# A tree-routed phase of a decoder: earlier row steps, and unpaced scatters and gathers

**Trace summary.** The page is one execution under the profiler, slowest core; times in us unless marked ns, Lnnn a source line. Parts: engine busy times, 40 slices in busy tenths (PEclk is TensorE's granted clock), DMA queues, the critical chain, the costliest instruction groups (busy, mean ns, idle before and its releaser), DMA issues. The chain is left out here.

```text
span 2369.6 us, 39518 instructions
## 1 busy us (share of the span) xinstructions
PE 1769.4 (75%) x14484; PEld 1210.5 (51%) x14484; DVE 1337.0 (56%) x3646; ACT 1099.5 (46%) x2273; POOL 746.5 (32%) x718
## 2 busy tenths in 40 slices
PE   3888552999875996756999386887788868843994
PEld 1555432445443664633799263555545535533774
DVE  3897587512134774643333365886369969853223
ACT  4675531333334776722344143774257657610441
POOL 1223201351353321155155101340133232165453
PEclk9888885899986998877999687899979979955997
DMA  4111361126514202112276200000000010011224
GB/s 158 83 83 82 97 239 45 47 86 168 160 48 151 98 2 59 28 39 89 82 234 213 78 1 19 28 28 10 3 1 2 2 37 28 11 49 60 63 79 137
DMA packets 145170, 173.18 MB, mean 73 GB/s; under 512 B 21073, under 2 KB 120593, under 8 KB 144049
## 3 DMA queue, kind: packets, MB, share of 16 engines
q1 hardware_dynamic: 125252, 129.09, 17.5%
q0 software_dynamic: 13248, 28.21, 3.5%
q10 hardware_dynamic: 6480, 13.37, 1.5%
HBM read 126.84 MB, written 79.05 MB: 87 GB/s over the span
## 5 line engine op out<-in xcount | busy, mean ns | idle before, releaser
L1151 PE MATMUL a_AV<-a_vx,a_pT 128*64 128x18 f32 (+1 forms) x3072 | 114.1, 223 | 33.7 <-DVE a_two L821 15.3
L1013 ACT ACTIVATE a_e<-a_e 128x512 f32<-128x512 f32 x192 | 110.2, 622 | 60.6 <-DVE a_e L843 60.4
L1151 PEld LDWEIGHTS a_AV<-a_vx,a_pT 128*64 128x64 f32 x3072 | 105.0, 145 | 62.7 <-issue 28.9
L1138 PE MATMUL a_TP<-ident,a_e 128*128 128x128 f32 x768 | 106.7, 282 | 19.3 <-ACT a_e L1013 18.8
L1018 ACT COPY a_pT<-a_TP 128x512 f32<-128x512 f32 x192 | 103.2, 588 | 38.2 <-PE a_TP L1138 38.1
L843 DVE TENSOR_TENSOR a_e<-a_S,a_mx 128x1024 f32<-128x1024 f32 x96 | 117.3, 1222 | 2.9
L1138 PEld LDWEIGHTS a_TP<-ident,a_e 128*128 128x128 f32 x768 | 87.9, 144 | 58.6 <-ACT a_e L1013 48.3
L1127 PE MATMUL a_S<-a_kbd,a_qT 64*64 64x512 f32 x768 | 115.1, 675 | 0.9 <-issue 0.6
L3614 POOL DMA_INDIRECT f_back<-f_ys,f_row x78 | 74.7, 957 | 115.1 <-DVE f_ys L3703 103.2
L840 DVE TENSOR_REDUCE a_mx<-a_S 128x16 f32<-128x1024 f32 x66 | 80.8, 1225 | 42.6 <-PE a_S L1127 41.4
L3753 ACT ACTIVATE f_h<-f_H,f_wt 128x256 f32<-128x256 f32 x156 | 65.9, 473 | 83.6 <-PE f_H L3829 83.6
(11 more groups left out here) (544 smaller groups left out, 4686.4 us busy)
## 6 DMA issues: line engine op xcount, KB each, us to landing
f_wt<-in_f_ew SPq DMA_DIRECT2D x39, 584.0 KB
f_slots<-in_blank SPq DMA_DIRECT2D x1, 18576.0 KB
f_wt<-in_f_leaf SPq DMA_DIRECT2D x94, 98.0 KB, 2.1
f_xs<-f_slots SPq DMA_DIRECT2D x47, 144.0 KB
memory_x_k<-w_stage ACTq DMA_DIRECT2D x24, 256.0 KB, 3.1
f_slots<-in_blank SPq DMA_DIRECT2D x1, 5760.0 KB
f_xs<-leaf_slots SPq DMA_DIRECT2D x22, 256.0 KB
leaf_out<-f_ys SPq DMA_DIRECT2D x22, 256.0 KB
```

The source lines that it names most:

```text
L1013: act.activation(eh, eh, ACT.Exp).then_inc(weights.sem, 1)
L1138: last = pe.transpose(TP[:, half, P * n:P * n + P], ev[:, 4 * half + n, :], k.ident[:, :])
L1151: last = pe.matmul(AV[64 * c:64 * c + 64, 2 * hp * W1:2 * (hp + 1) * W1], pT[:, hp, 64 * c:64 * c + 64], vx[:, g % 2, t, c, 2 * hp:2 * hp ...
```

**Old kernel.**

| | before |
|---|---|
| median of 3 runs | 2380.41 us (2371.55 to 2381.73) |
| the profiled execution | 2371.55 us, its span 2369.6 us |
| PE, DVE, ACT, POOL busy, share of the span | 75%, 56%, 46%, 32% |
| granted TensorE clock, mean | 0.86 |
| first scatter starts, last one starts | 443.96, 549.42 us |
| the first loads of scattered rows are issued (SyncE) | 497.56 us |
| first turned quad is copied (VectorE), last one | 514.13, 642.40 us |
| last TensorE instruction of the phase | 716.81 us |

**Task.**

```python
def _fff(x, node_w, node_b, w1, b1, w2, b2):
    ...
    for _ in range(DEPTH):
        pw = node_w[cur]
        score = jnp.einsum('nd,nd->n', xf, pw) + node_b[cur]
        cur = 2 * cur + 1 + (score >= 0).astype(jnp.int32)
    leaf = cur - N_NODES
    sel = jax.nn.one_hot(leaf, N_LEAVES, dtype=xf.dtype)
    hidden_all = jax.nn.relu(jnp.einsum('nd,ldh->lnh', xf, w1) + b1[:, None, :])
    hidden = hidden_all * sel.T[:, :, None]
    out = jnp.einsum('lnh,lho->no', hidden, w2) + sel @ b2
    return out.reshape(Bx, Sx, D)
q = _fff(x, q_node_w, q_node_b, q_w1, q_b1, q_w2, q_b2)
k = _fff(x, k_node_w, k_node_b, k_w1, k_b1, k_w2, k_b2)
v = _fff(x, v_node_w, v_node_b, v_w1, v_b1, v_w2, v_b2)
attn = jax.nn.softmax(jnp.einsum('bqd,bkd->bqk', q, k) * scale, axis=-1)
return jnp.einsum('bqk,bkd->bqd', attn, v)
...
x = x + _L0_ffn_ref(_layernorm(x, axis=-1), ...)
```

**Modification.** Two edits in one phase. The row steps, and all that is scheduled by i, start at tree step 23 instead of 29 (LAST comes out as 64 - 23 + 5 = 46, as before, so the loop has 70 rounds instead of 76). And GpSimd no longer waits, between scatters, for every fourth scatter to have landed, nor between the k and the v scatters, nor for the last k gathers before the v gathers, nor for each group of v gathers before the next. The waits of the users of that data stay.

```diff
@@ -1655,8 +1655,8 @@
     NM = NG * NC
-    ROWS_FROM = 29
-    LAST = 46
+    ROWS_FROM = 23
+    LAST = NM - ROWS_FROM + 5
     leaves_at = {8: 1, 14: 2, 20: 3}
     keys_at = {max(16 + 2 * g, 8 * g - 15): g for g in range(NG)}
     scores_at = {25 + 2 * g if g < NG - 1 else 42: g for g in range(NG)}
@@ -1732,10 +1732,6 @@
             for r in range(2):
                 pool.wait_ge(slot_ready.sem, slot_ready.after(r))
                 for t in range(NT):
-                    if t and t % 4 == 0:
-                        pool.wait_ge(scattered[r].sem, scattered[r].after(t - 1))
-                    elif r and t == 0:
-                        pool.wait_ge(scattered[0].sem, scattered[0].after(NT - 1))
                     pool.indirect_dma_start(out=slots[r][:, :], out_offset=bass.IndirectOffsetOnAxis(ap=slot[:, r, t:t + 1], axis=0),
                                             in_=xn[:, t, :], in_offset=None).then_inc(scattered[r].sem, 16)
@@ -1750,11 +1746,7 @@
             pool.wait_ge(stored[0].sem, 16 * NQ)
             pool.wait_ge(stored[1].sem, 16 * NQ)
-            for u in range(2):
-                pool.wait_ge(k_in[u].sem, k_in[u].after(NG // 2 - 1))
             for g in range(NG):
-                if g:
-                    pool.wait_ge(v_in[g - 1].sem, 16 * GT)
                 for t in range(GT):
                     pool.indirect_dma_start(out=got_v[:, GT * g + t, :], out_offset=None, in_=out_rows[1][:, :],
                                             in_offset=bass.IndirectOffsetOnAxis(ap=slot[:, 1, GT * g + t:GT * g + t + 1], axis=0))\
                         .then_inc(v_in[g].sem, 16)
```

**Effect.** New time over old: 1.0291, so slower.

The kernel with the change took 2444.4 us (median of 4 runs, 2441.11 to 2456.69), against 2377.97 us before: a ratio of 1.0291, 95% interval 1.0247 to 1.0337. It is slower. The profiled spans are 2443.0 and 2369.6 us, so the traces differ by 73.4 us, and nearly all of that lies in this phase. Its last update of x ends at 792.22 us (791.09 + 1.13), and before at 720.12.

A forecast was written before the change was run, and what follows sets the result against it. TensorE's main loop bounds the phase to 680.67 us, then a tail waiting for v gathers to 720.12. Ending at about 695 gains 25 us: from the median of 2380.4, forecast 2356 us, range 2342 to 2373.

The forecast's parts named there:

- The step that failed: TensorE's work up to its last tree product stays, plus attention pieces moved in from the tail; product ends at about 685 us.
- The term of 4 us: Attention pieces moving from the tail to ahead of TensorE's last tree product were estimated to add 4 us.
- 9 us were put in: Behind the last tree product, the last group's k turn, score, exponential, turn and product take about 9 us.
- The term of the 13 us: In the tail, GpSimd's waits between v gather groups sum to 13.0 us and go with the change.
- the 40 us that were put in: The v gathers start at about 648 us, need 32 x 1.25 = 40 us, and the last lands at about 690.
- The term of the earlier row steps: The 24 row steps begin six tree steps of 2.23 us earlier; rows and k gathers end about 14 us earlier.
- The strongest way to the other side: Unpaced scatters compete with row and weight loads, or gathers queue up; row steps stall: some 2390 us. Slower: chance 0.03.

**Why the prediction was wrong.**

**The direction.** The forecast was 2356 us, 1% faster. Measured was 2444.4 us, 2.9% slower.

**The main cause.** With the waits gone, GpSimd issues indirect DMAs one after the other, one per 1.26 us, 64 scatters over 82 us and later 36 gathers (one group for k, eight for v) over 45 us. From some 22 us into the scatters on, ScalarE and SyncE get their instructions forward only at a crawl, and in the gathers TensorE and VectorE do too. ScalarE stood idle for 8 to 19 us between instructions whose data was there, SyncE took 66.6 us instead of 19.0 for 16 weight loads, TensorE, which had been fully busy there, worked 13.4 us of 60 (460 to 520 us), having waited 36.2 us for one ReLU of ScalarE, and everything recovered within 10 us of the last DMA. With the waits dropped and the row steps left where they were, the kernel took 2442.15 us (ratio 1.0285 to the kernel before). With the waits kept and only the row steps earlier it took 2363.57 us (0.9953). Dropping the waits but putting a computation of GpSimd of 1.7 us, which waits for nothing, ahead of each group of four took 2368.39 us (0.998). So nearly all that the waits gave was their pause, and not the landing that they waited for.

**The step that failed.** The prediction held that the work of TensorE up to its last tree product stays as it is, plus 4 us, and put that product at 685 us. It came at 783.65. Removing a wait on GpSimd was taken as something that touches only GpSimd and those who wait for it. The first loads of scattered rows, put at about 485 us, were issued at 514.31, though the last k scatter had gone out at 483.06. In the trace with early row steps and all waits, the first quad is copied at 502.9 us and the last update of x follows 207.6 us later; with the change it is 561.6 and 229.5. So the unpaced scatters cost 58.7 us and the unpaced gathers a net 21.9 us. A kernel with paced scatters and unpaced gathers had a ratio of 1.0041 to the kernel before, 0.9% or 21 us above the 0.9953 of early row steps with all waits, as that split gives.

**The term of 4 us.** Even without a stall the last tree product would not have come at 685 us. The attention pieces that move in ahead of it were put at 4 us; with early row steps and all waits kept it started at 691.96 instead of 680.67, 11.3 us later. What stood behind it was sized right: 9 us were put in, and in the changed kernel the phase ended 7.6 us after that product.

**The term of the 13 us.** The waits between the v gathers (13.0 us in sum) were counted as a gain. Without them, and without the one ahead of the series, the stretch from the first quad to the end of the phase is 21.9 us longer. The gathers themselves took the 40 us that were put in (709.08 to 748.74).

**The term of the earlier row steps.** The row results were to come 14 us earlier. With all waits kept, the direction was right and the size too large. The phase ended 8.5 us earlier (711.64 instead of 720.12), and the first quad was copied 11.2 us earlier, where six tree steps of 2.23 us give 13.4. From the first to the last quad it took 131.6 us instead of 128.3. Why these 2.2 and 3.3 us went wasn't tried.

**The strongest way to the other side.** It was named as unpaced scatters that compete with the loads, for 2390 us. The direction and the culprit were right, the mechanism was not: in the stalled stretch the DMA engines were 19 to 41% busy, and the queue of GpSimd moved 8 scatters in 10 us, just as many as were issued. A kernel that let at most eight transfers be on the way, without a pause, took 2445.54 us, and its waits never bound. So neither bandwidth nor a backlog of data explains it.

**What stays open.** Whether something fills up behind GpSimd, and what, isn't shown. The Trainium skill, "Runtime: NRT & Kernel Launch", section "Instruction fetch mechanics", says that each sequencer fetches its instructions in pages by a DMA queue of its own. That would suggest starved fetches, and no run here shows them: the changed kernel has no packet of the instruction queues between 460 and 530 us, and then one in 530 to 540 and one in 540 to 560, just as the trace of before has one in 470 to 480 and one in 480 to 490. TensorE is at the same place of the program in both: the third turn of the selections by its rows starts at 475.70 before and at 537.42 after. So those packets came when they were due. Besides, single instructions were late one by one (8 to 19 us each on ScalarE), not a page at a time. A pause ahead of every eight instead of every four DMAs gave a ratio of 0.9984, and in the trace of its slowest execution small delays that begin after 500 us. That speaks for a limit on the mean rate between 0.60 DMAs per us (a phase 3.4 us longer than with the waits) and 0.79 (a full stall), but it doesn't prove one.

**What the trace of before may have held already.** The last phase of the decoder, which the change doesn't touch, issues 64 scatters too, without waits for landings; for most of the series only a computation of GpSimd of 1.04 us stands after every eight. Its timeline of ScalarE and TensorE, in the kernel before:

```profile
2093.16 0.21 ACT L3313 ACTIVATE f_e<-f_gap 128x4 f32<-128x4 f32 x1 [6.71 <-DVE f_gap L3173]
...
2131.48 0.20 ACT L3313 ACTIVATE f_e<-f_gap 128x4 f32<-128x4 f32 x1 [14.97 <-issue]
2134.65 0.58 ACT L3305 COPY f_xT<-f_PJ 128x512 f32<-128x512 f32 x1 [2.96 <-issue]
...
2130.76 1.11 PE L3356 MATMUL f_PJ<-ident,f_pay 128*128 128x128 f32 x4 [10.76 <-issue]
```

The scatters start at 2090.16 us, and some 20 to 40 us later idle times of 10 to 15 us appear on two engines for which the profile finds no releaser. Part of them is this phase's ordinary waiting: the same ScalarE instruction had been idle for 6.71 us ahead of 2093.16. But the copy at 2134.65 comes 2.8 us after TensorE had written what it reads (2130.76 + 1.11). Nothing was changed in that phase, so it isn't shown that the scatters cause this. These rows were a reason to give a slowdown more than a chance of 0.03.

**What to carry to other kernels.**

A wait of GpSimd between groups of indirect DMAs that looks like a loss of 2 us per group may be what lets the other engines run; before one is dropped, look in the same trace for a longer series without pauses and see whether the other engines show long idle times "<-issue", "remote" or with a releaser that makes no sense there. Where the order doesn't need the wait, keep the pause, or put useful work of GpSimd there: 1.7 us after every four DMAs was enough here, and after every eight it left small delays. When several engines slow down together and the DMA queues keep pace, look for the one engine that issues without a pause, and not only for a dependence.

**What the runs showed of the hardware.**

- Indirect DMAs of 128 rows of 512 bytes, issued by GpSimd every 1.26 us (0.96 us each, 0.30 us between), slow the other engines: after about 22 us of scatters ScalarE had idle times of 8 to 19 us between instructions, and SyncE took 66.55 us for loads that took 18.96; in the gathers two passes of one TensorE product were 2.8 us apart, and VectorE was 17 us late. Scatters to DRAM and gathers from it both do it; the gathers stopped TensorE for 25.9 us in the kernel that paced only its scatters, and there the stop began after ten of them.
- GpSimd itself isn't slowed, and its transfers land in time: in the run that waited for the group before the last one, the waits never bound.
- The stall ends within about 10 us of the last DMA. With a pause of 1.7 us after each four (0.60 DMAs per us) this phase ended 3.4 us later than with the waits; with the same pause after each eight (0.67 per us), in the trace of the longest of eight executions, 11.2 us later.
- The stop has its price in the clock too: the granted clock fell from 1.00 to 0.50 while TensorE stood, and its tree products then took 2.08 us instead of 1.12 for two passes.
